# Layer norm and alpha/beta of a gated delta-rule scan moved from the token loop into a stage in front of it

## What was changed

Layer norm, transposition, the alpha/beta projection and all arithmetic of alpha and beta are done for all sixteen chunks before the loop, in a software pipeline over the chunks; alpha and beta in four groups of four chunks (operations of 256 columns instead of 64). The transposed rows stay in the buffers that later hold raw expert weights. alpha, beta and minus alpha times beta of all chunks stay on chip. Normalising moves from DVE to ACT, the sign of beta from v's copy to the kept arrays (DVE now transposes v straight from PSUM). The loop keeps k, q, v, gate and the output; its slots are dealt out anew.

```diff
-PREP_SLOT = dict(
-    stats0=0, stats1=1, stats2=2, stats3=3, aggr0=4, aggr1=5, aggr2=6, aggr3=7, xn0=12, xn1=13, xn2=14, xn3=15,
-    ab_scan=24, z=25, minus_z=26, minus_abs_z=27, z_pos=29, v_scan=32, u_plus_2=33, u_rec=34, beta_den=35, minus_beta=36,
-    s=37, s2=38, h15=39, h13=41, h11=42, h9=43, k_unit=44, h7=45, h5=46, h3=47, k_scan=48, log1p=49, dt=50,
-    decay_log=51, gate_log=52, q_unit=56, q_scan=60)
+PREP_SLOT = dict(k_unit=28, k_scan=30, v_scan=34, q_unit=48, q_scan=52, gate_log=60)
...
-PREP_ACT_STEP = dict(rstd_log=2, rstd=2, xT=4, k_sq=5, q_sq=6, u=7, beta_exp=7, v_rows=7, k_relu=8, k_log=9, k_rinv=10,
-                     gate_abs=10, gate_exp=11, q_relu=11, gate_ln=12, q_log=12, q_rinv=13, alpha=13, gate_sig=14, gate_rows=15)
+PREP_ACT_STEP = dict(k_sq=1, q_sq=2, k_relu=3, k_log=4, k_rinv=6, q_relu=7, q_log=10, q_rinv=11, gate_abs=12, gate_exp=13,
+                     gate_ln=14, gate_sig=15, gate_rows=15)
...
-PREP_POOL_STEP = dict(beta_v=11, minus_alpha_beta=14, k_scaled=14, gate=15)
+PREP_POOL_STEP = dict(k_scaled=7, beta_v=12, gate=15)
...
-PREP_PE = ["xT", "ab", "k", "q", "v", "g", "k_norm", "q_norm"]
+PREP_PE = ["k", "q", "k_norm", "q_norm", "v", "g"]
+GA = 4
+AB_DVE = ["ab_scan", "z", "beta_den", "beta", "u_plus_2", "u_rec", "s", "s2", "h15", "h13", "h11", "h9", "h7", "h5", "h3",
+          "log1p", "dt", "decay_log", "minus_alpha_beta"]
+AB_ACT = ["beta_exp", "z_abs", "u", "z_pos", "alpha"]
...
 # PE
+            def turn(c):
+                pe.wait_ge(normed, c + 1)
+                if c >= 2:
+                    pe.wait_ge(xT_kept, c - 1)
+                for q in range(Q):
+                    ins = nc.tensor.transpose((ps_t, ps_k)[c % 2][:, P * q:P * q + P], xn[c % 2][:, q, :], ident[:, :])
+                ins.then_inc(turned, 1)
+
+            def project_ab(c):
...
+                for l in range(4):
+                    ins = nc.tensor.matmul((ps_n, ps_o)[g % 2][:, P * (c % GA):P * (c % GA) + P], wab[:, l, :],
+                                           xT(c).rearrange("p (q l b) -> p l q b", q=Q, l=4)[:, l, :, :],
+                                           start=(l == 0), stop=(l == 3))
+                ins.then_inc(ab_sums, 1)
...
             def chunk(i, p):
...
                     o_sum(*behind(i, p), OQ - 1)
                 if ahead(i, p):
                     prep(*ahead(i, p))
+                    k_norm(*ahead(i, p))
+                    q_norm(*ahead(i, p))
...
                     gates(*ahead(i, p))
-                    k_norm(*ahead(i, p))
-                    q_norm(*ahead(i, p))
...
 # ACT
+            def measure_rows(c):
+                act.wait_ge(measured, c + 1)
+                nc.scalar.activation(lnv[c % 2][:, :], mv[c % 2][:, :, 1], ACT.Ln, bias=eps_ln[:, :]).then_inc(scaled, 1)
+                act.wait_ge(scaled, 2 * c + 1)
+                nc.scalar.activation(rstd[c % 2][:, :], lnv[c % 2][:, :], ACT.Exp, scale=-0.5).then_inc(scaled, 1)
+
+            def normalise(c):
+                act.wait_ge(shifted, c + 1)
+                if c >= 2:
+                    act.wait_ge(turned, c - 1)
+                for q in range(Q):
+                    ins = nc.scalar.activation(xn[c % 2][:, q, :], xin[c % GA][:, q, :], ACT.Identity,
+                                               bias=shift[c % 2][:, q:q + 1], scale=rstd[c % 2][:, q:q + 1])
+                ins.then_inc(normed, 1)
+
+            def keep_xT(c):
+                act.wait_ge(turned, c + 1)
+                nc.scalar.activation(xT(c), (ps_t, ps_k)[c % 2][:, :], ACT.Copy).then_inc(xT_kept, 1)
...
+            for c in range(NC + 3):
+                if c < NC:
+                    measure_rows(c)
+                if 1 <= c <= NC:
+                    normalise(c - 1)
+                if 2 <= c < NC + 2:
+                    keep_xT(c - 2)
+                if c >= GA + 2 and c % GA == 2:
+                    for name in ("beta_exp", "z_abs", "u", "z_pos"):
+                        ab(c // GA - 1, name)
+                if c > GA + 2 and c % GA == 0:
+                    ab(c // GA - 2, "alpha")
+            ab(NC // GA - 1, "alpha")
             for name in PREP_ACT:
                 prep(name, 0, 0)
...
 # DVE
+            def measure(c):
...
+                for q in range(Q):
+                    ins = v.bn_stats(st[c % 2][:, q, :], xin[c % GA][:, q, :])
+                ins.then_inc(stats_seen, 1)
+                dve.wait_ge(stats_seen, c + 1)
+                for q in range(Q):
+                    ins = v.bn_aggr(mv[c % 2][:, q, :], st[c % 2][:, q, :])
+                ins.then_inc(measured, 1)
+
+            def shift_rows(c):
+                dve.wait_ge(scaled, 2 * c + 2)
+                nc.vector.scalar_tensor_tensor(shift[c % 2][:, :], mv[c % 2][:, :, 0], -1.0, rstd[c % 2][:, :],
+                                               ALU.mult, ALU.mult).then_inc(shifted, 1)
...
+            for c in range(NC + 4):
+                if c < NC:
+                    measure(c)
+                if 1 <= c <= NC:
+                    shift_rows(c - 1)
...
+                if c >= GA + 2 and c % GA == 2:
+                    for name in ("ab_scan", "z"):
+                        ab(c // GA - 1, name)
+                if c >= GA + 3 and c % GA == 3:
+                    for name in AB_DVE[2:-1]:
+                        ab(c // GA - 1, name)
+                if c > GA + 3 and c % GA == 0:
+                    ab(c // GA - 2, "minus_alpha_beta")
+            ab(NC // GA - 1, "minus_alpha_beta")
             for name in PREP:
                 prep(name, 0, 0)
```

More of the change, by code:

```diff
@@ L117, in scan @@
         q_bias = sb("q_bias", [P, 1])
-        wk, wq, wv, wg, wab, wout = (sb(n, [P, E]) for n in ("wk", "wq", "wv", "wg", "wab", "wout"))
+        wk, wq, wv, wg, wout = (sb(n, [P, E]) for n in ("wk", "wq", "wv", "wg", "wout"))
+        wab = sb("wab", [P, 4, E])
+        wab_in = sb("wab_in", [P, HG, 2 * HL])
         rmsw = sb("rmsw", [P, 1])
@@ L122, in scan @@
         neg_a = sb("neg_a", [P, HL])
-        xin = [sb(f"xin{p}", [P, Q, E]) for p in range(2)]
+        xin = [sb(f"xin{p}", [P, Q, E]) for p in range(GA)]
         xres = [sb(f"xres{p}", [P, Q, E]) for p in range(2)]
         x1 = [sb(f"x1_{p}", [P, Q, E]) for p in range(2)]
[L128 to L144, removed]
+        st = [sb(f"st{p}", [P, Q, 6]) for p in range(2)]
+        mv = [sb(f"mv{p}", [P, Q, 2]) for p in range(2)]
+        lnv, rstd, shift = ([sb(f"{n}{p}", [P, Q]) for p in range(2)] for n in ("lnv", "rstd", "shift"))
+        xn = [sb(f"xn{p}", [P, Q, E]) for p in range(2)]
+        ksq, qsq, kE, qE, gln, glog, gsig, gR, vS, aS = (
+            sb(n, [P, W]) for n in ("ksq", "qsq", "kE", "qE", "gln", "glog", "gsig", "gR", "vS", "aS"))
+        kS, qS, gE, kabS = ([sb(f"{n}{p}", [P, W]) for p in range(2)] for n in ("kS", "qS", "gE", "kabS"))
+        alpha, beta, mab = (sb(n, [P, NC * TC, HL]) for n in ("alpha", "beta", "mab"))
         states = sb("states", [P, TC, SD])
@@ L151, in scan @@
         sq = sb("sq", [P, TC, SD])
-        osq = sb("osq", [P, W])
-        olog, orinv, ounit, oE, og = (sb(n, [P, W]) for n in ("olog", "orinv", "ounit", "oE", "og"))
+        (z, z_abs, u, u2, urec, s1, s2, poly, polyb, zp, dtt, dlog, eb, eb1) = (
+            sq[:, n, :].rearrange("p (n h) -> p n h", h=HL) for n in range(14))
+        osq, ounit, oE, og = (sb(n, [P, W]) for n in ("osq", "ounit", "oE", "og"))
         consts = sem("consts")
@@ L161, in scan @@
         wout_ready = sem("wout_ready")
-        x_in = [sem(f"x_in{p}") for p in range(2)]
+        x_in = [sem(f"x_in{p}") for p in range(GA)]
+        wab_ready = sem("wab_ready")
+        measured, scaled, shifted, normed, turned, xT_kept, ab_sums, ab_dve, ab_act = (
+            sem("pre_" + n) for n in ("measured", "scaled", "shifted", "normed", "turned", "xT_kept", "ab_sums", "ab_dve", "ab_act"))
         x_res = [sem(f"x_res{p}") for p in range(2)]
@@ L177, in prep_at, with ab_at, xT @@
             return c * len(names) + names.index(name) + 1
+        def ab_at(names, g, name):
+            return g * len(names) + names.index(name) + 1
+        def xT(c):
+            return raw.w[c // (NC // 2)][:, :, :].rearrange("p e f -> p (e f)")[:, W * (c % (NC // 2)):W * (c % (NC // 2)) + W]
         def wait(eng, s, value):
@@ L207, in _, with load @@
         def _(sp):
-            def load(i, p):
-                c = 2 * i + p
-                wait(sp, prep_dve, prep_at(PREP, c - 2, "xn3") if not (isinstance(c, int) and c < 2) else 0)
+            def load(c):
+                if c >= GA:
+                    sp.wait_ge(normed, c - GA + 1)
                 for l in range(4):
-                    sp.dma_start(xin[p][32 * l:32 * l + 32, :, :], xc[c, l]).then_inc(x_in[p], 16)
+                    sp.dma_start(xin[c % GA][32 * l:32 * l + 32, :, :], xc[c, l]).then_inc(x_in[c % GA], 16)
             def load_res(i, p):
@@ L226, in store @@
```

(153 more changed lines are left out.)

77 lines of the change are left out of this document (15 added, 62 removed).

## The program it belongs to

```python
x = x + scan(layernorm(x), ...)
# scan(x):
q = x @ Wq;  k = x @ Wk;  v = x @ Wv
q = l2norm(q) / sqrt(D);  k = l2norm(k)
dt = softplus(x @ Walpha + dt_bias)
alpha = exp(-exp(A_log) * dt)
beta = sigmoid(x @ Wbeta)
def step(state, inp):            # over the 256 tokens
    q_t, k_t, v_t, a_t, b_t = inp
    state = a_t * state
    stored = einsum('bhij,bhj->bhi', state, k_t)
    delta = b_t * (v_t - stored)
    state = state + einsum('bhi,bhj->bhij', delta, k_t)
    return state, einsum('bhij,bhj->bhi', state, q_t)
out = rms_norm(out) * rms_w
return out * silu(x @ Wgate) @ Wout
```

## Baseline

| what | value |
|---|---|
| time, median of 3 runs | 2425.04 us |
| the profiled execution: time; span | 2425.28 us; 2423.6 us |
| first product of token 0 starts | 28.83 us |
| first statistics of layer norm start | 6.80 us |
| first and last start of a state's sum | 30.5 and 676.7 us |
| side work of DVE in the scan, busy: layer norm (L586, L591, L595) | 17.9 + 10.8 + 27.3 us |
| side work of DVE in the scan, busy: alpha and beta (L602 to L611, L632 to L667) | 111 us, in 23 operations a chunk, all but one of them 64 wide |
| mean of a 512-wide side operation of DVE (L599, L614, L617, L620, L626, L629, L673) | 678 to 709 ns |
| idle of DVE in front of L586 on the load of x; in front of L733 on ACT's decay | 18.0 us; 16.2 us in 15 waits |
| POOL products of 512 columns (o_unit, o_gated, beta_v, k_scaled, gate) | 1.07 to 1.27 us each, one of each a chunk |

### Profiler output for the unedited kernel

The page is one execution under the profiler, slowest core; times in us unless marked ns, Lnnn a source line. Parts: engine busy times, 40 slices in busy tenths (PEclk is TensorE's granted clock), DMA queues, the critical chain, the costliest instruction groups (busy, mean ns, idle before and its releaser), DMA issues. The chain is left out here.

```text
span 2423.6 us, 52034 instructions
## 1 busy us (share of the span) xinstructions
PE 1678.9 (69%) x16780; PEld 1358.1 (56%) x16780; DVE 1911.4 (79%) x4976; ACT 1431.7 (59%) x3721; POOL 1351.5 (56%) x1494
## 2 busy tenths in 40 slices
PE   4575766666645589993788888888885559999000
PEld 2454444545435278882577777777775437888000
DVE  7999999999978867773899999999984877777121
ACT  5676767676632367772587777777873236777000
POOL 3555555545510055543588888888872015553775
PEclk8777787878765599995899999999995559999555
DMA  1000000000231022331121112121213102333222
GB/s 28 14 14 27 14 27 14 27 14 27 84 105 53 4 71 81 80 77 46 34 55 50 54 51 54 54 55 49 55 30 113 36 12 76 80 81 72 73 78 58
DMA packets 188965, 122.58 MB, mean 51 GB/s; under 512 B 24320, under 2 KB 177824, under 8 KB 188704
## 3 DMA queue, kind: packets, MB, share of 16 engines
q1 hardware_dynamic: 154016, 75.18, 11.1%
q0 software_dynamic: 17408, 35.69, 6.1%
q10 hardware_dynamic: 17280, 8.40, 1.2%
HBM read 66.22 MB, written 44.04 MB: 45 GB/s over the span
## 5 line engine op out<-in xcount | busy, mean ns | idle before, releaser
L1039 POOL DMA_INDIRECT ffn_xs<-normed,ffn_tokeni x288 | 274.0, 951 | 480.8 <-DVE posi L1390 283.1
L1814 POOL TENSOR_TENSOR att_pl<-att_p,att_ph 128x384 f16<-128x384 f32 x512 | 463.8, 924 | 101.9 <-ACT att_ph L2034 93.3
L323 POOL TENSOR_TENSOR sq<-states,qS 128x256 f32<-128x256 f32 x256 | 250.9, 980 | 304.2 <-DVE states L733 303.2
L543 ACT ACTIVATE decayed<-states,alpha 128x64 f32<-128x64 f32 x1024 | 272.3, 336 | 177.2 <-DVE states L733 175.4
L2128 DVE TENSOR_REDUCE att_mx<-bank 128x3 f32<-128x384 f32 x512 | 276.3, 549 | 51.7 <-PE bank L1875 48.9
L379 PE MATMUL bank<-sq,ident 128*128 128x128 f32 x1024 | 250.1, 415 | 91.6 <-POOL sq L323 91.6
L2031 ACT ACTIVATE att_p<-bank 128x384 f32<-128x384 f32 x512 | 251.4, 491 | 101.0 <-PE bank L1908 73.1
L1224 ACT ACTIVATE ffn_h<-bank,b_cols 128x256 f32<-128x256 f32 x576 | 226.8, 475 | 129.6 <-PE bank L1134 115.9
L379 PEld LDWEIGHTS bank<-sq,ident 128*128 128x128 f32 x1024 | 221.4, 243 | 127.5 <-POOL sq L323 98.9
L2034 ACT ACTIVATE att_ph<-bank 128x384 f16<-128x384 f32 x512 | 251.9, 492 | 0.0
L1147 PE MATMUL bank<-w_h,ffn_hh 128*128 x1152 | 225.7, 223 | 16.1 <-issue 5.1
(11 more groups left out here) (327 smaller groups left out, 5131.1 us busy)
## 6 DMA issues: line engine op xcount, KB each, us to landing
slots<-ffn_ys SPq DMA_DIRECT2D x144, 128.0 KB
ffn_x_all<-x SPq DMA_DIRECT2D x16, 512.0 KB, 4.7
normed<-ffn_xn ACTq DMA_DIRECT2D x32, 256.0 KB, 2.3
att_qz<-att_qp SPq DMA_DIRECT2D x256, 32.0 KB
ffn_xs<-normed,ffn_tokeni POOLq DMA_INDIRECT x288
xin<-in_x SPq DMA_DIRECT2D x64, 64.0 KB, 2.0
xres<-in_x SPq DMA_DIRECT2D x64, 64.0 KB, 2.0
x<-x SPq DMA_DIRECT2D x64, 64.0 KB, 1.8
```

What stands on the lines that cost most here:

```text
L323: nc.gpsimd.tensor_tensor(sq[:, t, :].rearrange("p (h i j) -> p h i j", h=HL, i=D), states[:, t, :].rearrange("p (h i j) -> p h i j", h=HL ...
L543: ins = nc.scalar.activation(decayed[:, 64 * h:64 * h + 64], states[:, (t - 1) % TC, 64 * h:64 * h + 64], ACT.Copy, scale=alpha[p][:, t, h ...
L1039: pool.indirect_dma_start(xs[j % AHEAD][:, r, :], None, A["normed"], bass.IndirectOffsetOnAxis(ap=tokeni[:, BR * j + r:BR * j + r + 1], ax ...
L1814: nc.gpsimd.tensor_tensor(pl[:, h % RP, :], p32[:, h % RP, :], ph[:, h % RP, :], ALU.subtract).then_inc(low_done, 1)
```

## On the chip

New time over old: 1.0167, so slower.

The changed kernel takes 2464.03 us (median of 8 runs, 2462.21 to 2466.72) against 2423.83 us (8 runs) of the kernel before beside it: ratio 1.0167, 95% interval 1.0156 to 1.0178, that is 40 us slower. The profiled execution has a span of 2461.0 us.

The account below looks back on a forecast made before the run. DVE was taken to set the pace inside the token loop. The front was to add 70 us and fifteen chunks to give back some 6 us, for a predicted 2487 us, range 2450 to 2515.

Parts of the forecast that it names:

- the front: Stage before the token loop: first token starts near 100 us instead of 28.8 us, 70 us more.
- the loop's gain: Token loop: a chunk takes about 40.0 us instead of 40.4, so fifteen chunks give back some 6 us.
- 6.8 + 85 + 10 us: Front stage: first statistics at 6.8 us, 85 us from there, 10 us for chunk 0's keys, queries and gate.
- The busy time of the small operations is no measure of the gain: Token loop on DVE: alpha and beta's 64-wide operations, 0.2 us each, 111 us busy, mostly disappear between dependent chain steps.
- The front stage is all added: Before the loop: DVE's statistics, four groups at 11 us and rounds through ACT and PE, estimated 85 us, all added.
- ACT stands in front of k's product: Loop, square of k at step 1: k arrives near 7 us; ACT, ready at 3.0 us, stands before the next decay.
- the state of token 2 comes 3 to 4 us late: Each chunk of the loop: ACT's wait for k delays the state of token 2 by 3 to 4 us.
- the forecast one (40.0 us): Changed kernel's loop: a chunk takes about 40.0 us with k late and POOL's products still stalling DVE.
- the work taken away: Loop chunk: of 10.5 us on top of bare tokens, only about 4.5 us belongs to what the change removes.
- POOL's products hold DVE: Token loop: POOL's 512-wide products still stall DVE, 3 us or so a chunk.
- A chunk of 34.5 us: Faster case, chance 0.12: k in time and POOL's stalls fallen; loop gives back 90 us against 70, ending near 2405 us.

## Afterwards

### Why the prediction was right, and where a term was off

The main cause of the outcome: work that had mostly been free in the gaps of the token loop was put into a stage that runs before the first token and that nothing hides. With the softplus cut down to its positive part, the kernel before lost 9.0 us of its loop and the changed kernel 28.6 us of its front. In sum the first token starts at 108.3 us instead of 28.8 us, the loop shrinks from 647.9 to 608.9 us, and the kernel is 40 us slower (2464.03 against 2423.83 us). For the softplus, about half of the 40 us, this is shown by runs. For the rest (layer norm, transposition, projection, loads) it is read from the traces: with the softplus cut down in both kernels the front is still 52.1 us longer and the loop 29.3 us shorter.

**Direction and size.** The forecast was 2487 us, 62 us slower, with a range down to 2450 us. It was slower by 40 us. Both terms were under-sized: the front (+70 forecast, +79.5 measured) and the loop's gain (6 forecast, 39.0 measured). The second error was the larger, and the first took 9.5 us of it back, which was luck. The sum had also been rounded: its own terms for the front, 6.8 + 85 + 10 us, make 101.8 us, 73 us more than before and not 70, and 70 less 6 is 64 and not 62. The chances, 0.84 for slower and 0.04 for same, were too sure of the size: with a margin of 2% the measured 1.7% counts as the same.

**The busy time of the small operations is no measure of the gain: right.** The forecast held that a 64-wide operation of 0.2 us disappears between two dependent steps of the token chain. With six polynomial steps a chunk (32.6 us busy) left out, the loop of the kernel before became 1.2 us shorter. In one token of its trace four small aggregations of the layer norm stand between the steps, and that token took 1.84 us from product to product, where a bare one takes 1.87. The change took 157 us of DVE's side work out of the loop (fifteen sixteenths of the 56 us of layer norm and the 111 us of alpha and beta, which are 21 operations a chunk and not 23), and the loop became 39 us shorter. The Trainium skill, VectorE: DVE Perf Modes, section "The DRAIN you can't avoid", says that the next operation does not start until the pipe is empty, but that one that is not held starts earlier. This case's trace agrees with the second half: an independent operation of 0.17 to 0.21 us starts some 0.08 us before the step in front of it has ended, and the dependent step behind it starts, with or without it, 0.43 to 0.49 us after the start of the step before. The same page of the Trainium skill, section "Rules for kernel authors", advises to minimize the count of operations; in this loop 90 such operations less were worth 1.2 us.

**The front stage is all added: right, its length under-sized.** The forecast had 85 us from the first statistics to chunk 0's keys; it was 91.4 us (6.55 to 97.95), and the first statistics' start and chunk 0's own 10.3 us were as forecast. The work of DVE had been over-sized and its waits under-sized: sixteen chunks of statistics at 1.7 us and four groups at 11 us would be some 71 us and leave 14 us for waits, while in the trace DVE is busy for 61.9 of the 91.4 us and idle for 29.5 us. Of that it waits 11.1 us for the projection on PE, 8.7 us for alpha from ACT and 6.8 us for loads of x; the loads had been put at nothing. With six of the steps left out of each group the front shrank by 10.8 us, about the 11 us that DVE needs for them in four groups, so none of the groups is hidden.

**ACT stands in front of k's product: the mechanism right, the term mis-sized.** The forecast held that the square of k, moved from ACT's step 5 to step 1, finds PE still busy, so that the decay behind it and the state of token 2 come late. The step that failed is "the state of token 2 comes 3 to 4 us late". It came 28.1 us late over fifteen chunks, 1.9 us each. Two things had been left out. The first is that k's product took 1.04 us and not the 1.90 us that it takes in a chunk of the kernel before. There the granted clock is 0.50 (1.2 GHz), behind 6.50 us in which PE was busy for 1.15 us; here it is 1.00 (2.4 GHz), right behind the last output sum's 3.9 us of matmuls without a pause. These are the windows of the two products, before and after:

```profile
245.30:248.90 3.60, 3.60 (x5) 1.53 (x6) 3.43 (x9) 1.58 (x5) 1.92 (x2) 0.50 0.00 0
...
302.70:304.50 1.80, 1.80 (x6) 0.64 (x5) 1.04 (x3) 0.70 (x2) 0.75 (x1) 1.00 0.00 0
```

The second is that DVE is itself 0.95 us late at that point, because POOL's gate product holds its first state sum. Of the 1.9 us by which the measured chunk (38.1 us) is shorter than the forecast one (40.0 us), this term explains 1.1 to 2.1 us. The rest of the loop was sized well: without the 28.1 us of waits, as an estimate from the rows, it would have given back 39.0 + 28.1 = 67.1 us, 4.5 us for each of fifteen chunks, which is what the forecast put to the work taken away. That gain includes the 16.2 us of waits behind the square of k that the loop before already had and that the forecast's terms did not name; set against them, only 11.9 us of the 28.1 us are new. With the square of k one token later, the waits fell by 20.3 us and the loop by 20.0 us: the wait was real, and on the path.

**POOL's products hold DVE: right, about as sized.** The forecast put 3 us a chunk to steps of DVE's chain that stand while POOL runs one of its five 512-wide products; in one chunk of the trace (297.76 to 336.16 us) five steps are longer than usual by together 3.6 us. With one of the five products left out the loop fell by 15.4 us and the state's sums by 14.3 us. Before the change these stalls had partly fallen on the polynomial's steps and the outer product; with that work gone they fell on the state's sum (109.4 to 154.7 us). That is one reason why taking work out returned so little: the stalls stayed and changed their victim. In the kernel before without the six polynomial steps it shows as well: the state's sums grew from 109.4 to 123.3 us.

**The way to the other side.** A chunk of 34.5 us was named as the case for a faster kernel. Even with the square of k one token later the loop came to 588.9 us, 36.8 us a chunk, and with a front of 109.2 us that is still 21 us more than the kernel before (698.1 against 676.7 us to the last sum).

**Left open.** How the 39.0 us divide between layer norm, loads and alpha/beta was not measured by a run for each; the trace before has 11.2 us of waits for x in the loop, and the softplus is worth 9.0 us. Nor was the front run with the groups dealt out between the chunks' statistics, which might have hidden part of their time.

### What to carry to other kernels

Before work is taken out of a loop that an in-order engine paces by a dependent chain, count what the loop pays for it: a short independent operation between two dependent ones can be nearly free, and then moving it to a place where nothing hides it adds its price there and returns little. Take one such operation out and time it, or compare a step that has it with one that has not, before moving the rest. When operations are dealt out anew, look for the one whose producer is still busy with older work; one token later was worth 20 us here.

### What the runs showed of the hardware

While POOL multiplies 512 columns, a DVE operation with both inputs in SBUF that starts after it ends only 0.2 to 0.3 us behind it: sums of 0.42 us took 1.37 to 1.38 us beside POOL products of 1.52 to 1.53 us, and the outer product 0.92 us beside one of 1.12 to 1.13 us. Transpositions and reductions beside such a product kept their 0.70 to 0.71 and 0.41 to 0.45 us. The Trainium skill, GPSIMD Engine Reference, section "Key points", says that GpSimd shares its SBUF interfaces with VectorE and contends with DVE instructions that have two SBUF inputs; this case's traces agree, and show the contention as a stand for the rest of the product. POOL seems to stand as well, though no run tested it: in one chunk its three products of 1.52 to 1.53 us each began 0.02 to 0.03 us after an outer product of DVE, and the one of 1.12 us began beside a reduction. A reciprocal of 256 columns takes 1.75 us and one of 64 columns 0.55 us, so widening it from 64 to 256 columns saves a fifth of the time. The other steps go from about 0.21 to 0.43 us for four times the columns, which saves half.
